# First softmax layer: an output band moved to slot 4 two items on, a rotation's sum behind the maxima, bias chunks in fewer operations

**Trace summary.** How to read it: one execution, slowest core, us unless ns; L and a number is a source line. 1 busy time by engine, 2 the same in 40 slices (tenths; PEclk the granted TensorE clock), 3 DMA queues, 4 the chain that set the end, 5 groups by cost and what they waited for, 6 DMA issues and landing times.

```text
span 2102.9 us, 37537 instructions
## 1 busy us (share of the span) xinstructions
PE 1932.1 (92%) x14840; PEld 1540.0 (73%) x14840; DVE 1275.8 (61%) x2554; ACT 1038.9 (49%) x1848; POOL 724.0 (34%) x1033
## 2 busy tenths in 40 slices
PE   5789998899999999999999999878999979899997
PEld 5666665777888888788878887666777747777765
DVE  6665673555566666666666665454656624776753
ACT  3424443554556555665665655543455534254542
POOL 6899990750232322222222225265000325100001
PEclk8967898988999999999999999989999969899998
DMA  3000000201112111212121212011000101000001
GB/s 113 27 2 2 2 3 2 77 8 36 41 58 54 61 41 51 61 51 61 51 61 51 61 51 56 16 52 60 1 2 2 41 28 44 1 3 2 2 2 41
DMA packets 45677, 72.47 MB, mean 34 GB/s; under 512 B 4768, under 2 KB 14112, under 8 KB 45504
## 3 DMA queue, kind: packets, MB, share of 16 engines
q1 hardware_dynamic: 35248, 52.05, 8.0%
q10 hardware_dynamic: 9776, 17.44, 3.2%
q0 software_dynamic: 480, 0.60, 0.1%
HBM read 67.44 MB, written 2.23 MB: 33 GB/s over the span
## 4 chain that ended last, share of the span: by engine, by line
PE 81%; DVE 6%; POOL 4%; issue 4%; ACT 3%; DMA 2%; POOLq 0%; SPq 0%; ACTq 0%; DVEq 0%
PE PS L1673 50%; PE PS L1908 4%; PE PS L2029 4%; PE PS L1796 4%; PE PS L1870 3%; PE PS L1852 3%; PE PS L1964 3%; PE PS L1890 2%; PE PS L1689 1%; PE PS L2040 1%; DVE small L1366 1%; PE PS L2041 1%; PE PS L2043 1%; PE PS L1818 1%; ACT fa L1019 1%
## 5 line engine op out<-in xcount | busy, mean ns | idle before, releaser
L1673 PE MATMUL PS<-wC,xT 128*128 128x256 f32 (+2 forms) x1776 | 305.2, 327 | 13.3 <-POOL bias_attn L759 6.9
L1019 ACT ACTIVATE fa<-PS 128x384 f32<-128x384 f32 (+1 forms) x384 | 181.6, 526 | 231.4 <-PE PS L1873 230.1
L1673 PEld LDWEIGHTS PS<-wC,xT 128*128 128x128 f32 x1776 | 260.6, 200 | 39.2 <-issue 15.9
L1366 DVE TENSOR_REDUCE small<-PS 128x3 f32<-128x384 f32 (+1 forms) x384 | 213.3, 598 | 79.9 <-PE PS L1852 78.0
L659 POOL CAST wC<-stage 128x512 fp32r<-128x512 f32 x97 | 63.1, 651 | 402.3 <-PE PS L1673 231.0
L1673 PE MATMUL PS<-wC 128*128 128x512 f32 x768 | 190.9, 405 | 10.1 <-POOL wC L862 10.1
L862 POOL TENSOR_TENSOR wC<-fa,wC 128x512 fp32r<-128x512 f32 x64 | 85.3, 1353 | 302.8 <-ACT wC L1137 302.7
L1673 PEld LDWEIGHTS PS<-wC 128*128 128x128 f32 x768 | 145.4, 191 | 57.5 <-issue 20.8
L1673 PE MATMUL PS<-xT,wC 128*128 128x256 f32 x1152 | 150.6, 290 | 2.2 <-issue 2.2
L1673 PEld LDWEIGHTS PS<-xT,wC 128*128 128x128 f32 x1152 | 142.7, 193 | 9.6 <-issue 9.6
L1673 PE MATMUL PS<-rt,wC 128*128 128x256 f32 x1152 | 149.7, 288 | 0.0
(11 more groups left out here) (266 smaller groups left out, 3884.6 us busy)
## 6 DMA issues: line engine op xcount, KB each, us to landing
fa<-scratch_G ACTq DMA_DIRECT2D x66, 256.0 KB, 4.3
stage<-in_w_l1a_q SPq DMA_DIRECT2D x32, 256.0 KB, 3.2
stage<-in_w_l1a_g SPq DMA_DIRECT2D x32, 256.0 KB, 2.9
stage<-in_w_l1a_o SPq DMA_DIRECT2D x32, 256.0 KB, 2.9
stage<-in_w_l1a_kv SPq DMA_DIRECT2D x17, 256.0 KB, 3.1
stage<-in_w_l2a SPq DMA_DIRECT2D x12, 256.0 KB, 2.7
stage<-in_w_l3a SPq DMA_DIRECT2D x12, 256.0 KB, 2.7
x<-in_x SPq DMA_DIRECT2D x4, 512.0 KB, 9.6
```

The costliest lines, as they stand in the source:

```text
L1019: E.sig(act.activation(V.pt[:, 2 * (i % 2) + j, 0:cols], PS[:, j, 0:cols], ACT.Exp, scale=c["scale"]), "pt")
L1366: E.sig(dve.tensor_reduce(nm[:, o_ % 2, 0:n, h:h + 1].rearrange("p t h -> p (t h)"), PS[:, 2 + j, 0:384 if c["causal"] else 512].rearrange ...
L1673: ins = pe.matmul(dst, a, b_, start=(i == 0), stop=(i == len(terms) - 1), skip_group_check=True)
```

**Starting point.**

| what | value |
|---|---|
| median of 3 runs | 2111.92 us (2106.23 to 2111.93) |
| profiled execution: time, span | 2104.62 us, 2102.9 us |
| granted TensorE clock, mean of the span | 0.937 of full speed |
| busy share: PE, DVE, ACT, POOL | 92%, 61%, 49%, 34% |
| chain that ended last: PE, DVE, POOL | 81%, 6%, 4% |
| 94 to 128 us: PE busy 24.41 of 34 us, clock | 0.65 |
| 152 to 210 us: PE busy 53.01 of 58 us, clock | 0.74 |
| 210 to 268 us: PE busy 55.36 of 58 us, clock | 0.88 |
| 268 to 326 us: PE busy 52.66 of 58 us, clock | 0.97 |

**Reference program.**

```python
qkv = jnp.einsum('bsh,oh->bso', hidden_states, w_qkv) + b_qkv
qkv = qkv.reshape(B, S, N_KV, Q_PER_KV + 2, HEAD_DIM)
q = _rope(qkv[:, :, :, :Q_PER_KV].reshape(B, S, N_HEADS, HEAD_DIM), cos, sin)
k = _rope(qkv[:, :, :, Q_PER_KV], cos, sin)
v = qkv[:, :, :, Q_PER_KV + 1]
...
scores = jnp.einsum('bqhd,bkhd->bhqk', q, k) * SM_SCALE
scores = jnp.where(mask[None, None], scores, jnp.finfo(scores.dtype).min)
probs = jax.nn.softmax(scores, axis=-1)
ctx = jnp.einsum('bhqk,bkhd->bqhd', probs, v).reshape(B, S, HIDDEN)
out = jnp.einsum('bsh,oh->bso', ctx, w_dense) + b_dense
```

**Modification.** In the first softmax layer alone (`not c["full"]`): the second output product of item b - 2 moves from slot 13 of item b - 1 to slot 4 of item b (that of the last item stays in slot 13); the first moves from slot 12 to slot 13; the transposes of the normalized rows move from slots 4 and 5 to slots 5 and 7, their normalization from slots 3 and 4 to slots 4 and 6. The last addition of the rotation of "q1" is issued behind the maxima of the next slot; the copies of the key heads go ahead of those of "q1", and their low parts change places. The first transposes of a later layer's weights go from slot 18 to slot 20. In all layers a bias chunk is split into three bf16 rows by five operations in place of seven, which work on 33 partitions and on 1, from partition 0, in place of single rows.

```diff
-WEIGHT_SLOTS = {18: 0, 32: 1, 49: 2, 66: 3}
+WEIGHT_SLOTS = {20: 0, 32: 1, 49: 2, 66: 3}
...
-        4: [("m", b, 0)] + part("v0") + [("n", b, 0)],
-        5: part("v1") + [("n", b, 1)],
+        4: [("m", b, 0)] + [("r", b - 2, 1)] * (not c["full"]) + part("v0") + [("n", b, 0)] * c["full"],
+        5: part("v1") + [("n", b, int(c["full"]))],
...
-        7: [("x", b - 1, 3)] + turns(2, 1),
+        7: [("x", b - 1, 3)] + turns(2, 1) + [("n", b, 1)] * (not c["full"]),
...
-        12: [("m", b, 2), ("r", b - 1, 0)],
-        13: [("r", b - 1, 1)],
+        12: [("m", b, 2)] + [("r", b - 1, 0)] * c["full"],
+        13: [("r", b - 1, k) for k in range(2) if k == int(c["full"]) or (k and b == BATCH)],
...
-                    for m, r in enumerate((32, 64, 64)):
-                        E.link(pool.tensor_tensor(st[r:r + 1, :], st[r:r + 1, :], hi[r:r + 1, :], ALU.subtract))
-                        ins = pool.tensor_copy(hi[r:r + 1, :], st[r:r + 1, :])
-                        if m < 2:
+                    for m, r in enumerate((33, 1)):
+                        E.link(pool.tensor_tensor(st[0:r, :], st[0:r, :], hi[0:r, :], ALU.subtract))
+                        ins = pool.tensor_copy(hi[0:r, :], st[0:r, :])
+                        if m < 1:
                             E.link(ins)
...
-                    if part == "q1" and not c["full"]:
-                        heads_of(b, 1, 1, None)
...
+                    if not c["full"] and slot % 16 == 2 and 0 <= slot < 64:
+                        heads_of(slot // 16, 1, 1, None)
...
-                    E.sig(dve.tensor_tensor(dst, dst, tv, ALU.add), "qe")
+
+                def sums_late(k):
+
+                    return not c["full"] and c["parts"][k] == "q1"
+
+                def rotated_sum(b, k):
+                    part = c["parts"][k]
+                    dst = V.qf if part[0] == "q" else V.kf
+                    E.to(l, b)
+                    E.sig(dve.tensor_tensor(dst, dst, V.tmp[:, :, 0:dst.shape[2], :], ALU.add), "qe")
...
-                late = {12: (1, 0), 13: (1, 1), 4: (0, 2), 5: (0, 3)}
+                late = {12: (1, 0), 13: (1, 1), 4: (0, 2), 5: (0, 3)} if c["full"] else {12: (1, 0), 13: (1, 1), 4: (0, 3), 5: (0, 2)}
+                norms = (3, 4) if c["full"] else (4, 6)
                 for slot in range(FIRST_SLOT, LAST_SLOT):
                     b, i = divmod(slot, 16)
                     if 0 <= slot < 64:
                         maxima(slot)
+                    for what, nb, k in extras(c, slot - 1):
+                        if what == "p" and sums_late(k):
+                            rotated_sum(nb, k)
...
-                    if 3 <= i < 5 and 0 <= b < BATCH:
-                        norm(b, i - 3)
+                    if i in norms and 0 <= b < BATCH:
+                        norm(b, norms.index(i))
```

More of the change, by code:

```diff
@@ L1074, in work @@
                         slot = (b + 1) % 2 if what == "n" else out_slot(b)
+                        if what == "n" and not c["full"] and b >= 2:
+                            E.to(l, b - 2)
+                            E.need("out", 2)
+                            E.to(l, b)
                         E.need(*(("lnT", k + 1) if what == "n" else ("ot", k + 1)))
@@ L1399, in norm @@
                     E.need("lnT", t)
+                    if not c["full"]:
+                        E.need("qe", 3)
                     E.sig(dve.tensor_scalar(V.ln, x[:, 2 * ((b + 1) % BATCH) + t, :], amv[:, i, t, 0:1], anw[:, 1, i, t:t + 1],
@@ L1416, in rests @@
                     E.to(l, b)
-                    E.need("sd" if c["rope"] is None else "sh", n + 1)
+                    E.need("sd" if c["rope"] is None else "sh", n + 1 if c["full"] or n < 2 else 6 - n)
                     part = c["parts"].index(("k" if k else "q") + str(hh)) if c["rope"] is None else None
@@ L1437, in project @@
                         rotate(V.kf, PS[:, bank, :].rearrange("p (t a h d) -> p t a h d", t=TT, a=2, d=HD)[:, :, 0])
+                        rotated_sum(b, k)
                         return
@@ L1444, in project @@
                     rotate(V.qf if part[0] == "q" else V.kf, by_tiles(PS[:, bank, :]))
+                    if not sums_late(k):
+                        rotated_sum(b, k)
                 def work(what, b, k):
```

**After the run.** The edit saved 1.3% of the run time.

| what | before | after |
|---|---|---|
| median time | 2111.93 us (2106.23 to 2112.27, 4 runs) | 2082.14 us (2080.04 to 2087.36, 4 runs) |
| profiled execution: time, span | 2104.62 us, 2102.9 us | 2083.52 us, 2081.8 us |
| granted TensorE clock, mean of the span | 0.937 | 0.946 |

The ratio of the times is 0.9869, with a 95% interval of 0.9843 to 0.9894: the change makes the kernel 27.7 us faster (2111.93 x 0.0131), where 9 us were forecast. The two traces hold 21.1 us of it, because the profiled execution of before lay 7.3 us under its median and that of after 1.4 us over its own. The clock did not rise in one lucky trace alone: in the 38 executions of the kernel before that were timed beside the experiments it was 0.931 to 0.941 (median 0.935), in the four of the changed kernel 0.945 to 0.949.

The account below looks back on a forecast made before the run. The prediction took TensorE, nearly unbroken in the first softmax layer, to lose short waits for GpSimd and VectorE; 4 + 5 - 1 + 1 = 9 us, from 2111.92 to 2103 us, range 2095 to 2110.

Parts of the forecast that it names:

- Fewer waits should also spare some stretches at the lower clock: First softmax layer: with fewer TensorE waits, some stretches at the lower clock are spared, a gain of about 1 us.
- Output band: Products leaving slot 12 bare 2.5 us of wait in three items; in slot 4 they give back 1 to 2 us.
- Rotation's sum: Slot 3: with the maxima ahead of q1's sum, TensorE's wait nearly goes; 5 us gained together over four items.
- Bias chunks: Layer entry: two chunks on GpSimd's path each lose one subtraction and one copy, shortening TensorE's 6.85 us wait by 3.8 to 4 us.
- The way to the other side: Slot 4: VectorE's band addition waits for products, delaying slot 5; 3 us per item, about 2115 us; chance of slower 0.06.

**Why the prediction was wrong.**

The direction was right, the size was not: 9 us were forecast and 27.7 us measured. **The main cause of the measured gain is that the same matmuls of the first softmax layer ran for less time at the lower clock.** In the two traces the layer goes from 271.72 to 253.35 us; 14.3 us of these 18.4 us are busy time of the same 2832 matmuls, at a mean granted clock of 0.88 in place of 0.82, and only 4.1 us are idle time. The layer's earlier start gives 3.0 us more. All executions together say the same: with only the rotation's sum moved behind the maxima (the late sum) they had a median clock of 0.935 and a median time of 2111.2 us, with only the extra work in its new order 0.9405 and 2101.7 us, with both 0.9435 and 2093.6 us, with the whole change 0.9465 and 2082.1 us. From 0.935, which is also the median of the kernel before, to 0.9465 there are some 52 us less at half clock; if work there takes up to twice as long (twelve matmuls took 2.90 us in place of 1.67 us), that is worth up to 26 us, an estimate from these numbers.

- **"Fewer waits should also spare some stretches at the lower clock, about 1 us."** This is the step that failed most: it was worth some 14 us. The clock of 0.74 and 0.88 stood in the windows before, but the prediction priced the waits and gave no working for this term. At a mean clock of 0.82 the layer had about 98 us at half clock to win back from; after the change it had about 61 us. What a half-speed stretch costs stood in the rows: a slot's 16 mask matmuls took 0.44 us in place of 0.33 us and a pair of second scores 0.58 us in place of 0.39 us, from 246.43 us on, behind the wait of 1.76 us in slot 3, until the masks were back at 0.33 us at 259.20 us. Across seven versions of the kernel with the same 2832 matmuls in the layer, one trace of each, its idle time stayed within 28.0 and 32.1 us, while its busy time ran from 225.3 to 239.9 us and made the difference in length. The Trainium skill, "TensorE: Matmul & The Clock Gate", section "A second HAM failure mode: psum-queue depth-cycling", says that short idle stretches between groups of matmuls can be enough to send the clock back and forth; this case's trace before agrees as far as it goes, with a wait of 1.76 us ahead of that stretch and one of 0.43 us in it. The wait alone does not decide it: with the new order alone TensorE waited 1.72 us at the same place, and the item had a clock of 0.97.
- **"Output band: net about 1 us lost."** Wrong in sign, and again by the clock. Moving the products alone gave 7.6 us (ratio 0.9964, 0.9947 to 0.9981); in its trace the layer is 6.3 us shorter, 5.5 us of it busy time of the same matmuls, while TensorE's idle time, which is what the term priced, fell by only 0.8 us. The wait of 0.8 us laid bare in slot 12 was forecast rightly (0.87 us): the slot gives up 3.00 us of products and fell by 2.03 us, from 4.21 to 2.18 us. The third item's slots 4 and 5, where one of the two products now stands, together went from 7.37 us before, at a clock of 0.52, to 6.64 us after, at full clock and with a product more.
- **"Rotation's sum: 5 us."** The wait of 1.76 us did go, but alone the late sum brought nothing (ratio 1.0015, 0.9999 to 1.0031). VectorE's work was only reordered, and TensorE waited a little later for the normalized rows, 1.54 and 1.21 us in the third item where 1.76 and 0.43 us had been. With the new order it paid: both together gave 0.9923, against 0.9964 for the order alone, about 8.6 us. The output product covers most of the wait that the sum passes on: over the layer TensorE waited 9.6 us for the normalized rows with the late sum alone and 3.2 us with both. This dependence between the two parts is what adding up separate terms could not give.
- **"Bias chunks: 3.8 to 4 us, all inside the wait."** The mechanism was right, and in the trace with this part alone the layer starts 4.0 us earlier. But the measured gain of this part alone is about 8 us (ratio 0.9962, 0.9943 to 0.9982). Behind the shorter wait the first projections and transposes ran at a clock of 0.89 in place of 0.68 and took 10.70 us in place of 13.95 us. And "all inside the wait" overlooked a second wait: while a later layer runs, GpSimd splits the second softmax layer's bias ahead of weights that TensorE needs. There the wait fell from 3.54 to 1.64 us and the 24 matmuls behind it from 7.31 to 5.70 us, 3.5 us together.
- **The way to the other side**, VectorE held up in slot 4 by the addition of the band at 3 us in each item, came only in small: in the third item VectorE waited 1.05 us for the products there, and TensorE then 0.42 us for the normalized rows. Over the layer TensorE's waits for these rows add up to 2.6 us after and 3.7 us before.

Bias chunks alone and the other two parts together make 8 + 16 = 24 us, which agrees with 27.7 us within the intervals of the three ratios. That less time at half clock made most of the gain is shown; that the clock follows from TensorE's gaps in this layer is borne out, not settled. Six extra matmuls, their result unread, in front of the third item's wait in the kernel before brought that item from 59.52 to 52.91 us at full clock, as short as in the changed kernel (53.02 us), but with such matmuls in all four items and at the entry the kernel gained nothing (ratio 0.9999). Putting TensorE's wait for the sum back into the changed kernel cost 3.4 us, with overlapping intervals, in place of the 10 to 16 us expected if that wait were what lowers the clock; but the wait that came back was shorter than before (1.27 and 0.86 us where 1.81 and 1.76 us had been). Which gap of the first two items holds the clock down there was not tried.

**What to carry to other kernels.**

Where the granted clock of a stretch is under 1, compare the busy time of the same matmuls across versions before counting waits: here 14 of 18 us were in it. An operation taken off the critical wait on an engine that works in order only moves the wait to the next consumer, unless other work is put where it comes out; price two such edits together. A product moved out of a slot shortens it by its own length less the wait that it uncovers, here 3.00 less 0.87 us; its price is what it costs in the slot that takes it. Where an operation is made cheaper in all layers, look for every wait behind it, and not only for the longest one.

**What the runs showed of the hardware.**

- The same kernel's time follows the clock from run to run. In 31 executions of the kernel before, the eight with a mean granted clock of 0.933 had a median of 2112.2 us, the three at 0.939 one of 2104.35 us, and the one at 0.941 took 2100.0 us. So a single profiled execution can be several microseconds off the median.
- VectorE's sum of two 128x512 tiles took 0.68 us as a rule. When a two-input addition on GpSimd (1.27 us) was running as it started, it took what was left of that addition and 0.55 or 0.56 us more: 1.80 us with 1.24 us left, 1.69 us with 1.13 us, 1.18 us with 0.63 us. Beside GpSimd's one-input multiplication, which runs 2.00 us, it took 0.68 or 0.69 us when the multiplication had started 0.55 us or more before, as in the row at 225.82 us after, and 0.82, 0.93 and 1.04 us when it had started 0.41, 0.30 and 0.19 us before, as if only its first 0.7 us stood in the way (an estimate from these sums). The Trainium skill, "SBUF — State Buffer", section "SBUF: two separate sides", says that VectorE and GpSimd share a pair of ports and that an operation with two SBUF inputs waits until the other engine's is done; the sums beside the addition agree with that, those beside the multiplication do not.
- On GpSimd a subtraction over 33 rows of 512 took 1.15 us, as over 1 row, and a copy 0.60 us for either: the wider operations of the new bias split cost nothing more.
